# Issuing the row and column tables of a convolution from ScalarE instead of SyncE

### Which function is being tuned?

```python
# layer 0, x: (4, 64, 256, 256) f32
k = einsum('ijk,imk->ijmk', hx, hy)[0].transpose(2, 0, 1)
y = irfft2(rfft2(x, s=(512, 512)) * rfft2(k, s=(512, 512)) / 512)[..., :256, :256]
x = y + x * bias[:, None, None]
# layer 1
f1 = haar2d(x)
acc = 0
for i in range(2):
    f4 = einsum('bchw,oc->bohw', f1 * v[i], conv_w[i])
    acc = acc + sign(f4) * relu(abs(f4) - tau[i])
out = haar2d(acc, inverse=True) + x
```

### Which lines change?

The issues of `toep_x` and `toep_y` for all units but the first two of each move from SyncE's program into ScalarE's. Each table's issue stands behind a copy of ScalarE that has waited for the same matmuls, or for work that follows them: `toep_x` of unit u+2 behind the copy of the row product of unit u (`take_rows`, which waits for `rows_psum`), `toep_y` of unit u+2 behind the first split of the convolution of unit u (`split_high`, which waits for `conv_ready`, set by VectorE once it has read the result of those matmuls). The semaphores and the data moved stay the same.

```diff
--- before.py
+++ after.py
@@ -260,6 +260,10 @@
             slot = result_place[v][0]
             return done[:, slot, :, :] if slot < RING else spare[slot - RING]
 
+        def toeplitz_of(axis, cp, low):
+            row = taps_dram[axis * CH + 2 * cp]
+            return bass.AP(tensor=row.tensor, offset=row.offset + low, ap=[[1, P], [PAD, 2], [1, SIDE - low]])
+
         block = ctx.enter_context(nc.Block())
 
         @block.sync
@@ -286,19 +290,13 @@
             sp.dma_start(taps_dram[:, :], taps).then_inc(taps_stored, 16)
             sp.wait_ge(taps_stored, 16)
 
-            def toeplitz_of(axis, cp, low):
-                row = taps_dram[axis * CH + 2 * cp]
-                return bass.AP(tensor=row.tensor, offset=row.offset + low, ap=[[1, P], [PAD, 2], [1, SIDE - low]])
-
             def load_x(u):
                 _, h, cp = unit_place(u)
-                after(sp, rows_psum, u - 1)
                 low = 0 if h else P
                 sp.dma_start(toep_x[:, u % 2, :, low:SIDE], toeplitz_of(0, cp, low)).then_inc(x_loaded[u % 2], 16)
 
             def load_y(u):
                 _, _, cp = unit_place(u)
-                after(sp, conv_psum, u - 1)
                 sp.dma_start(toep_y[:, u % 2, :, :], toeplitz_of(1, cp, 0)).then_inc(y_loaded[u % 2], 16)
 
             def edge_rows(n, block):
@@ -350,11 +348,7 @@
                 load_x(u)
                 load_y(u)
             for step in range(STEPS):
-                if step + 1 in fwd_at and fwd_at[step + 1] + 2 < N_UNITS:
-                    load_x(fwd_at[step + 1] + 2)
                 if step in fwd_at:
-                    if fwd_at[step] + 2 < N_UNITS:
-                        load_y(fwd_at[step] + 2)
                     for u in range(fwd_at[step] + 1, min(fwd_at[step] + 7, N_UNITS)):
                         if img_free_after[u] == fwd_at[step]:
                             load_img(u)
@@ -511,6 +505,19 @@
                 after(act, coef_psum, u - 1)
                 nc.scalar.copy(parts[:, u % 2, 0, :], conv[:, u % 2, :, :].rearrange("p c w -> p (c w)")).then_inc(high_ready, 1)
 
+            def load_x(u):
+
+                _, h, cp = unit_place(u)
+                act.wait_ge(rows_psum, u - 1)
+                low = 0 if h else P
+                act.dma_start(toep_x[:, u % 2, :, low:SIDE], toeplitz_of(0, cp, low)).then_inc(x_loaded[u % 2], 16)
+
+            def load_y(u):
+
+                _, _, cp = unit_place(u)
+                act.wait_ge(conv_psum, u - 1)
+                act.dma_start(toep_y[:, u % 2, :, :], toeplitz_of(1, cp, 0)).then_inc(y_loaded[u % 2], 16)
+
             def split_mid(u):
                 act.wait_ge(rest_ready, u + 1)
                 nc.scalar.copy(parts[:, u % 2, 1, :], rest[:, :]).then_inc(mid_ready, 1)
@@ -556,6 +563,8 @@
                     cols_to_high(inv_at[step - 1])
                 if step - 1 in fwd_at:
                     split_high(fwd_at[step - 1])
+                    if fwd_at[step - 1] + 2 < N_UNITS:
+                        load_y(fwd_at[step - 1] + 2)
                 if step - 3 in fwd_at:
                     take_coef(fwd_at[step - 3])
                 if step in item_at:
@@ -564,6 +573,8 @@
                     take_spec(item_at[step + 2])
                 if step + 1 in fwd_at:
                     take_rows(fwd_at[step + 1])
+                    if fwd_at[step + 1] + 2 < N_UNITS:
+                        load_x(fwd_at[step + 1] + 2)
                 if step - 1 in fwd_at:
                     split_mid(fwd_at[step - 1])
                 if step + 1 in inv_at:
```

### What does the profiler show before the change?

How to read it: one execution, slowest core, us unless ns; L and a number is a source line. 1 busy time by engine, 2 the same in 40 slices (tenths; PEclk the granted TensorE clock), 3 DMA queues, 4 the chain that set the end, 5 groups by cost and what they waited for, 6 DMA issues and landing times.

```text
span 1946.7 us, 45549 instructions
## 1 busy us (share of the span) xinstructions
PE 1825.5 (94%) x16912; PEld 1690.7 (87%) x16912; DVE 1521.0 (78%) x1910; ACT 1477.3 (76%) x2564; POOL 1271.6 (65%) x772
## 2 busy tenths in 40 slices
PE   5989998899989999899998999989998999988878
PEld 4889997899979999789988999879998999977767
DVE  3435668999966768999995767799997666799988
ACT  2666777788867777788885777868896777778866
POOL 1335888866745676876783666787674577687860
PEclk9999999999999999999999999999999999988989
DMA  6998775577778888567778888757777888833447
GB/s 192 279 276 230 219 222 164 150 223 217 232 240 266 241 259 247 152 202 227 221 222 254 241 258 253 228 150 222 223 217 248 265 251 250 251 127 125 127 140 246
DMA packets 291320, 426.12 MB, mean 219 GB/s; under 512 B 25824, under 2 KB 159392, under 8 KB 291104
## 3 DMA queue, kind: packets, MB, share of 16 engines
q1 hardware_dynamic: 291104, 423.21, 71.8%
HBM read 287.67 MB, written 134.48 MB: 217 GB/s over the span
## 4 chain that ended last, share of the span: by engine, by line
PE 70%; DVE 14%; DMA 6%; issue 5%; ACT 3%; POOL 2%; SPq 1%; DVEq 0%; POOLq 0%; ACTq 0%
PE ps L459 10%; PE ps L416 10%; PE ps L407 9%; PE ps L470 9%; PE ps L429 7%; PE ps L443 6%; PE ps L406 5%; PE ps L418 5%; PE ps L478 5%; PE ps L444 5%; DVE mixed L619 3%; DMA toep_y<-taps_dram 3%; DVE mixed L626 3%; DVE cols L635 2%; DVE conv L611 1%
## 5 line engine op out<-in xcount | busy, mean ns | idle before, releaser
L730 POOL TENSOR_TENSOR rest<-conv,parts 128x512 f32<-128x512 f32 x256 | 411.4, 1607 | 456.0 <-ACT parts L512 421.6
L737 POOL TENSOR_TENSOR mixed<-mixed,t_sb 128x1024 f32<-128x1024 f32 x256 | 527.9, 2062 | 150.1 <-ACT mixed L536 148.4
L626 DVE SCALAR_TENSOR_TENSOR mixed<-mixed,signs 128x1024 f32<-128x1024 f32 x256 | 418.9, 1636 | 3.7 <-POOL mixed L737 3.6
L611 DVE SCALAR_TENSOR_TENSOR conv<-img,bias_sb,ps 128x256 f32<-128x256 f32 x512 | 222.3, 474 | 197.0 <-PE ps L418 183.5
L744 POOL TENSOR_TENSOR coef<-mixed 128x512 f32<-128x512 f32 x256 | 344.5, 1346 | 5.0 <-DVE mixed L626 5.0
L407 PE MATMUL ps<-toep_x,img 128*128 128x128 f32 x2048 | 337.0, 277 | 10.5 <-DMA toep_x<-taps_dram 6.2
L459 PE MATMUL ps<-mix,spec 64*128 64x128 f32 x4096 | 301.5, 287 | 34.0 <-DVE mixed L619 27.0
L416 PE MATMUL ps<-toep_y,rows 128*128 128x256 f32 x1024 | 312.7, 387 | 18.0 <-DVE conv L611 12.4
L619 DVE TENSOR_TENSOR mixed<-ps,v_sb 128x1024 f32<-128x1024 f32 x256 | 310.4, 1213 | 3.4 <-PE ps L459 3.4
L459 PEld LDWEIGHTS ps<-mix,spec 64*128 64x128 f32 x4096 | 253.4, 189 | 65.8 <-issue 31.9
L407 PEld LDWEIGHTS ps<-toep_x,img 128*128 128x128 f32 x2048 | 281.5, 193 | 12.8 <-issue 12.4
(11 more groups left out here) (54 smaller groups left out, 2836.7 us busy)
## 6 DMA issues: line engine op xcount, KB each, us to landing
toep_y<-taps_dram SPq DMA_DIRECT2D x256, 256.0 KB, 4.7
conv_dram<-conv SPq DMA_DIRECT2D x256, 256.0 KB, 5.3
img<-in_x SPq DMA_DIRECT2D x128, 512.0 KB, 5.6
done<-conv_dram SPq DMA_DIRECT2D x214, 256.0 KB, 5.1
out<-done SPq DMA_DIRECT2D x214, 256.0 KB, 4.8
img<-in_x SPq DMA_DIRECT2D x128, 256.0 KB, 4.3
toep_x<-taps_dram SPq DMA_DIRECT2D x128, 256.0 KB, 4.2
toep_x<-taps_dram SPq DMA_DIRECT2D x128, 128.0 KB, 3.9
```

The costliest lines, as they stand in the source:

```text
L626: V.scalar_tensor_tensor(mixed[:, k % 3, :], mixed[:, k % 3, :], 0.0, signs[:, k % 2, :], ALU.max, ALU.mult).then_inc(soft_ready, 1)
L730: G.tensor_tensor(rest[:, :], conv[:, u % 2, :, :].rearrange("p c w -> p (c w)"), parts[:, u % 2, 0, :], ALU.subtract).then_inc(rest_ready, 1)
L737: G.tensor_tensor(v, v, t_sb[:, h * ITEMS + q, :].unsqueeze(2).to_broadcast([P, 16, CH]), ALU.subtract).then_inc(diff_ready, 1)
```

### How long did it take before?

| | before |
|---|---|
| time, median of 3 runs | 1940.84 us (1940.07 to 1949.99) |
| time of the profiled execution | 1948.51 us |
| its span | 1946.7 us |
| PE busy (matmul) | 1825.5 us, 94% |
| DVE busy | 1521.0 us, 78% |
| ACT busy | 1477.3 us, 76% |
| POOL busy | 1271.6 us, 65% |
| DMA queue q1 | 423.21 MB, 71.8% of 16 engines' span |
| `toep_y` transfers, SyncE's queue | 256 of 256 KB, 4.7 us from issue to landing |
| `toep_x` transfers, SyncE's queue | 128 of 256 KB, 4.2 us; 128 of 128 KB, 3.9 us |
| chain that ended last | PE 70%, DVE 14%, DMA 6%, issue 5%, ACT 3% |

### Did it help?

Slower: a run takes 1.0% more time than it did.

The changed kernel is slower. Its median is 1966.43 us (four runs, 1962.78 to 1967.49) against 1944.59 us for the kernel before in the same comparison (1940.07 to 1949.99). The ratio is 1.0100 with a 95% interval from 1.0082 to 1.0117, which is about 19 us (0.0100 x 1944.6; the two medians are 21.8 us apart). One traced execution can lie some us from the median of its kernel (1948.51 us for the traced one of before, 1962.78 us for that of the changed kernel, spans of 1946.7 and 1960.9 us), so totals are taken from all runs, and the traces tell where the time goes.

A forecast was written before the change was run, and what follows sets the result against it. The matrix engine was taken as the limit over most of the span, the column table's loop in the first stage. 1940.8 us plus 7 us there, nothing elsewhere, gave 1948 us, range 1932 to 1968.

The forecast's parts named there:

- The first stage is bound by a loop through the column table's flight: First stage, about 36 convolution-only steps: a two-step loop of 6.6 us, including the column table's 4.95 us flight, sets the pace.
- the issue moves 0.9 us, or 1.5 if the copy must end first: First stage: ScalarE issues the column table later, behind its copy waiting for VectorE, making the loop 7.5 to 8.1 us.
- The loss of 16 to 27 us shrinks to 7: First stage: later issue costs 16 to 27 us over 36 steps; a shorter flight leaves about 7 us.
- The give-back: First stage: half to two thirds of the loss returned, as tables no longer queue behind image and store transfers.
- Elsewhere a microsecond costs nothing: Outside the first stage: a table has two steps of 6 to 7 us for its 5 us, so lateness adds nothing.
- the row table keeps its moment: Row table issued by ScalarE: its time of issue was claimed unchanged, with no cost given.
- nothing starts much earlier: SyncE loses two waits, but its next transfer waits for VectorE's convolution result anyway, so no gain was counted.
- ScalarE's two issues of 0.37 us fit narrowly: Full step on ScalarE: 0.74 us of issues fit into idle times of 1.02 and 1.03 us.
- The other side: First stage: tables overtake bulk transfers, steps shrink from 3.3 to 2.93 us, saving 12 us; chance of over 0.5% faster 0.13.

### Why was the prediction right in direction and inside its range, and where steps failed?

The prediction said 1948 us, 7 us more, with a range up to 1968. Measured was a ratio of 1.0100 [1.0082, 1.0117], about 19 us more: inside the range, and near its upper end. The likeliest of the three outcomes was given as within 0.5% (0.45, against 0.42 for slower by more); it came out slower by 1.0%. That the total stayed inside is in part luck: the range was wide enough to hold a second loss, as large as the first, that none of the prediction's terms had.

The main cause of the slowdown is that the tables are issued at other moments; above all, the column table is issued later. SyncE issued it when the column matmuls ended. ScalarE issues it behind a copy that also waits for VectorE to read their result, 0.9 us later, and in the first stage, where only the convolution runs, the flight of this table is what TensorE waits for. With that later wait alone, put into the original kernel for the units of the first stage and nothing moved to ScalarE, the first stage took 8.8 us longer and the kernel 0.50% (0.33 to 0.67%), about half of the change's 1.0%. With the wait late everywhere, still with nothing on ScalarE, it took 1.37% longer, more than the change itself.

The rest comes from three short places where VectorE waits for small transfers of edge rows and a 256 KB table is now issued ahead of them. With both tables left on ScalarE but the column table issued ahead of the copy, 8.2 of the 9.7 us of the first stage came back, yet the kernel was still 0.75% (0.49 to 1.00%) slower than the original: the row table alone upsets these places as well.

Point by point:

- *The first stage is bound by a loop through the column table's flight, and the issue moves 0.9 us, or 1.5 if the copy must end first.* Right: the trace has 0.89 us of VectorE in the chain, and the issue 0.01 us behind the copy's start, so the smaller figure.
- *The loss of 16 to 27 us shrinks to 7, since the flight shortens in a queue of its own.* The size was near (9.7 us measured) and the reason wrong, so this nearness is luck. (The give-back leaves 5 to 14 us; 7 is from its lower part.) The flight did not shorten: its median in this stage was 4.7 us against 4.8, and 5.3 against 4.7 us over the whole kernel. What was too large is the number of turns. The prediction had the loop close in every second of 36 steps, 18 times; the chain of waits goes through 11 flights of the column table in this stage before and 12 after, and 12 x 0.89 us is 10.7 us. In between it runs through TensorE's own work, as from 70.27 to 81.05 us, from one table's issue to that of the third unit on. The Trainium skill, DMA: Bandwidth & Descriptors, "Issuing engines are not separate DMA queues", says that transfers from several engines run on the same 16 DMA engines and interleave; the trace agrees, with 71.8% of the engines' time in one queue before and 48.9% + 22.8% in two after.
- *Elsewhere a microsecond costs nothing, the row table keeps its moment, and nothing starts much earlier.* This is the step that failed, a term that was put at nothing. In most full steps it is true (units 36 to 96 and 164 to 224 keep step to 0.01 us each). But in three places, where VectorE waits for the edge rows of the image before, it is not. The row table used to stand behind the return of the edge rows, because SyncE issues in order; ScalarE issues it 1.2 to 2.8 us earlier relative to the unit (at the first place 13.3 against 16.1 us after the row copy that opens the place), ahead of the return. The column table of the step, which used to leave before VectorE's stall, now waits for its end and flies then too (12.6 against 6.9 us). The return reaches VectorE 1.7 to 3.4 us later, and the three places lose 9.2 us. 3.2 us of it are the return's longer flight; 3.3 us are there already when the edge rows have been fetched, and ahead of this fetch, too, ScalarE issues a row table that used to stand behind it. That part was read from the trace and not tested by itself. With three row tables moved ahead of the bulk transfers in the original kernel and its one queue, these places lost 8.9 us in the trace, and the kernel was slower by 0.21% (0.07 to 0.35%), about 4 us. With the row table alone on ScalarE they lost 8.3 us, with the column table alone 9.5, so either is enough and the two do not add.
- *ScalarE's two issues of 0.37 us fit narrowly.* They fit with all room to spare: they take none of its time. The next copy starts 0.53 us after the one ahead of the issue, with the issue as without.
- *The other side: the tables overtake the bulk and the kernel ends at 1929 us.* In the changed kernel the first stage grew by 9.7 us. With the row table alone on ScalarE it was 2.1 us shorter, and traces of kernels with the same code in this stage differ by 2 to 3 us, so this overtaking brought nothing that can be told from scatter.

What stays open: the two isolated parts add up to 0.71%, and the change costs 1.00%, so 0.29%, 5.6 us, have no run of their own; the intervals would allow for a good part of it. Open too is why the same 256 KB cost 8.9 us in the three places when issued three transfers ahead of the return and 3.8 us directly ahead of it; why the kernel with the three early row tables lost only 4 us in total; why the places lost more (11.8 us) with the column table early on ScalarE than in the changed kernel; and whether the second queue, or the row table ahead of it, has a cost of its own at the fetch of the edge rows.

### What carries over to other kernels?

A transfer that is moved to another engine "behind something that waits for the same semaphore" takes on all waits of its new place: look for what the new neighbour waits for in addition, and price it in the stage where this transfer's flight closes the loop. Moving transfers off an in-order queue also takes away an order that nobody wrote down; look in the trace for small transfers that an engine is stalled on, and see which large ones would now start ahead of them. Comparing one instruction of each unit between two timelines finds such places at once.

### What did the runs show of the hardware?

An issue on ScalarE's queue ran beside its copies and cost them nothing: issue at 85.34 us in the changed kernel, 0.01 us after the start of the copy that stands ahead of it in the program, the copy ending at 85.95, the next one starting at 85.86. Two queues brought neither bandwidth nor shorter flights: 217 GB/s over the span against 219, and 5.3 against 4.7 us for the column table (4.7 against 4.8 us in the first stage). A small transfer's time depended on where in the burst a 256 KB table stood: with the table directly ahead of it 4.66 to 4.76 us, with three other transfers between them 5.88 to 6.80 us, with none ahead 4.91 to 5.08 us, each from issue to the waiting engine's start at three places of one trace.
